# A decoder layer in fp32: self-attention by products of its weights, key squares summed on ScalarE, another order of the work in each step

**Profiler page.** How to read it: one execution, slowest core, us unless ns; L and a number is a source line. 1 busy time by engine, 2 the same in 40 slices (tenths; PEclk the granted TensorE clock), 3 DMA queues, 4 the chain that set the end, 5 groups by cost and what they waited for, 6 DMA issues and landing times.

```text
span 1634.5 us, 34749 instructions
## 1 busy us (share of the span) xinstructions
PE 1458.6 (89%) x9744; PEld 1205.3 (74%) x9744; DVE 1270.0 (78%) x3827; ACT 693.5 (42%) x1526; POOL 1060.8 (65%) x1023
## 2 busy tenths in 40 slices
PE   3799999999999989999999989458999999998685
PEld 2688888888888878888888878346777777776453
DVE  3688888888888888888888887445787887665586
ACT  3344444454443444444444443123444444443453
POOL 3457776776776766776776776436677777777221
PEclk8799999999999999999999999679999999999899
DMA  7332322322322311211211215858788877784896
GB/s 272 105 126 77 106 95 84 113 78 94 113 72 97 106 49 61 84 48 58 86 49 57 82 50 134 308 169 251 233 256 245 245 237 237 245 249 119 347 421 260
DMA packets 182291, 250.08 MB, mean 153 GB/s; under 512 B 30796, under 2 KB 158873, under 8 KB 177700
## 3 DMA queue, kind: packets, MB, share of 16 engines
q1 hardware_dynamic: 148500, 173.38, 33.7%
q0 software_dynamic: 27648, 69.28, 11.4%
q10 hardware_dynamic: 6032, 6.13, 1.1%
HBM read 138.03 MB, written 119.02 MB: 157 GB/s over the span
## 4 chain that ended last, share of the span: by engine, by line
PE 43%; DVE 30%; issue 10%; DMA 8%; POOL 4%; ACT 2%; SPq 1%; DVEq 0%; ACTq 0%; POOLq 0%
PE bank_g L1595 8%; PE bank_c L596 7%; PE bank_y L1614 5%; PE bank_x L1577 5%; DVE q_ss L1001 5%; DMA results<-expert_out_scratch 4%; PE bank_a L596 4%; PE bank_d L742 4%; PE bank_c L707 3%; PE bank_c L689 3%; DMA expert_out_scratch<-y,target 2%; DVE q_work L1024 2%; DVE o2t L931 2%; DVE q_work L1014 2%; DVE stage_b L1043 2%
## 5 line engine op out<-in xcount | busy, mean ns | idle before, releaser
L1536 POOL DMA_INDIRECT expert_out_scratch<-y,target x320 | 316.7, 990 | 124.2 <-issue 86.6
L556 POOL DMA_INDIRECT slot_scratch<-xrow x256 | 271.6, 1061 | 189.4 <-DVE xrow L1172 118.0
L596 PE MATMUL bank_c<-wq_w,x1t 128*128 128x512 f32 x768 | 189.7, 398 | 15.4 <-DVE q_work L1014 12.3
L1595 PE MATMUL bank_g<-gu,x_turned 128*128 (+1 forms) x1408 | 196.4, 283 | 6.0 <-issue 4.7
L742 PE MATMUL bank_d<-wo_w,o2t 128*128 128x256 f32 x1536 | 193.5, 286 | 2.0 <-DVE o2t L931 2.0
L742 PEld LDWEIGHTS bank_d<-wo_w,o2t 128*128 128x128 f32 x1536 | 187.7, 193 | 2.7 <-DVE o2t L931 2.7
L1595 PEld LDWEIGHTS bank_g<-gu,x_turned 128*128 128x128 f32 x1408 | 174.6, 195 | 17.9 <-issue 16.1
L501 POOL TENSOR_TENSOR q_rs<-q_ve,minus_half 128x8 f32<-128x8 f32 x64 | 137.4, 2146 | 76.7 <-DVE q_ve L1003 72.9
L1651 ACT ACTIVATE x_turned<-bank_x 128x512 f32<-128x512 f32 x176 | 105.1, 597 | 190.9 <-PE bank_x L1577 187.6
L596 PEld LDWEIGHTS bank_c<-wq_w,x1t 128*128 128x128 f32 x768 | 141.9, 190 | 53.5 <-DVE q_work L1014 21.3
L815 ACT ACTIVATE q_work<-q_work 128x512 f32<-128x512 f32 x128 | 80.6, 630 | 168.5 <-DVE q_work L1014 168.1
(11 more groups left out here) (237 smaller groups left out, 3219.7 us busy)
## 6 DMA issues: line engine op xcount, KB each, us to landing
x_rows<-slot_scratch SPq DMA_DIRECT2D x320, 136.0 KB
results<-expert_out_scratch SPq DMA_DIRECT2D x32, 1152.0 KB, 10.3
slot_scratch<-zeros SPq DMA_DIRECT2D x16, 816.0 KB, 4.5
dp<-in_down SPq DMA_DIRECT2D x161, 64.0 KB, 9.9
slot_scratch<-zeros SPq DMA_DIRECT2D x8, 1088.0 KB, 9.6
gu<-in_gate_up SPq DMA_DIRECT2D x11, 768.0 KB, 9.7
expert_out_scratch<-y,target POOLq DMA_INDIRECT x320
token_row_scratch<-xrow SPq DMA_DIRECT2D x32, 136.0 KB, 1.7
```

What stands on the lines that cost most here:

```text
L556: nc.gpsimd.indirect_dma_start(out=slot_d[:, :], out_offset=bass.IndirectOffsetOnAxis(ap=xrow[slot][:, SLOT8 + k:SLOT8 + k + 1].bitcast(U3 ...
L596: last = nc.tensor.matmul(target, left[a][:, c, :], right(b, c), start=(n == 0 and c == 0), stop=(n == len(PASSES) - 1 and c == C - 1))
L1536: nc.gpsimd.indirect_dma_start(out=y_d[:, :], out_offset=bass.IndirectOffsetOnAxis(ap=target[n % 8][:, j:j + 1], axis=0), in_=y[s % 4][:, ...
L1595: mm = nc.tensor.matmul(bank_g[:, s % 2, j * P:(j + 1) * P], xt[s % 2][:, j, c, :], w, start=(c == 0), stop=(c == C - 1))
```

**Timings so far.**

| what | before |
|---|---|
| time, median of 3 runs | 1638.33 us (1634.11 to 1643.78) |
| profiled execution | 1636.26 us, span 1634.5 us |
| PE busy | 1458.6 us (89% of the span) |
| VectorE (DVE) busy | 1270.0 us (78%) |
| GpSimd (POOL) busy | 1060.8 us (65%) |
| ScalarE (ACT) busy | 693.5 us (42%) |

**Reference program.**

```python
# self-attention
x_norm = (x - mu) / jnp.sqrt(var + EPS) * gamma + beta
q = x_norm @ qkv[:, :KEY]
k = x_norm @ qkv[:, KEY:2 * KEY]
v = x_norm @ qkv[:, 2 * KEY:]
scores = jnp.einsum('bsk,btk->bst', q, k) * scale
scores = jnp.where(causal[None], scores, -jnp.inf)
attn = jax.nn.softmax(scores, axis=-1)
out = (attn @ v) @ o_proj
return out + residual
...
x = _layernorm(x + _L0_attn_ref(x, ...), axis=-1)
# cross-attention: keys and queries are divided by their root mean square
q = (hidden_states @ Wq + bq)   # 16 heads of 128
k = (encoder_hidden_states @ Wk + bk)   # 4 heads of 128
q = _rmsnorm(q, qn_w)
k = _rmsnorm(k, kn_w)
...
```

**Patch.**

- Before the pipeline, TensorE multiplies weights with each other: Wq by the transpose of Wk, and half of Wv by `o_proj` (`fuse`). A tile is then projected once, by 512 columns, to x·Wq·Wkᵀ and x·Wv·Wo/2. The scores are the first half, turned, times the normalised tile itself, whose turned fp32 copy is kept (`xn_full`). The probabilities times the second half are the output of self-attention; the matmul with `o_proj` and its eviction are gone.
- The probabilities are turned as they come from the exponential. The division by their sum is done in the residual addition (`x1_add`), which forms half of the former sum and takes a quarter of the epsilon in the norm.
- The squares of the keys, before a GpSimd product and a VectorE reduction, are four ScalarE instructions that square and sum; VectorE keeps the small step after them.
- The stage lists of all four compute engines are reordered. The loads of expert weights at the end of the phase wait for other semaphores, and some buffers lie elsewhere; those edits and the list of semaphores are left out below.

```diff
-        qkv_w = [sb(f"qkv_w{n}", [P, C, 3 * D], F32R) for n in (HI, LO)]
-        x_g, x_n, v = (sb(name, [P, D]) for name in ("x_g", "x_n", "v"))
+        qkv_w = [sb(f"qkv_w{n}", [P, C, 2 * D], F32R) for n in (HI, LO)]
+        x_g, x_n = (sb(name, [P, D]) for name in ("x_g", "x_n"))
         qk = sb("qk", [P, 2 * D])
+        v = qk[:, D:2 * D]
...
-        qkt = sb("qkt", [P, 2 * C, P])
-        s1, p1, p1n, p1t = (sb(name, [P, P]) for name in ("s1", "p1", "p1n", "p1t"))
-        o1t = sb("o1t", [P, C, P])
+        tt = sb("tt", [P, C, P])
+        xnf = sb("xn_full", [P, C, P])
+        s1, p1, p1t = (sb(name, [P, P]) for name in ("s1", "p1", "p1t"))
...
 
-            def square_keys(t):
-                pool.wait_ge(sig["k_biased"], t + 1)
-                nc.gpsimd.tensor_tensor(k2s[:, :, :], k2[:, :, :], k2[:, :, :], ALU.mult).then_inc(sig["k_squared"], 1)
-
             def scale_queries(t):
                 pool.wait_ge(sig["q_rstd"], 2 * t + 2)
                 nc.gpsimd.tensor_tensor(q2s[:, half:, :], q2[:, half:, :],
...
@@ -562,9 +561,9 @@
             def step(a, b, c, d, e, f):
                 at(d, power_keys)
                 at(d, scale_keys)
+                at(c, power_h1)
                 at(d, scale_queries)
                 at(a, power_x)
-                at(c, power_h1)
                 at(a, scale_x)
                 at(d, bias_values)
                 for k in range(6):
@@ -573,7 +572,6 @@
                 for k in range(6, TOP_K):
                     at_slot(f, scatter, k)
                 at(c, power_queries, 0)
-                at(c, square_keys)
                 at(c, power_queries, 1)
 
             def far_pages_ready():
...
                 pe.wait_ge(sig["xn_lo"], t + 1)
-                product(bank_a[:, 1, :], xnt, lambda b, c: qkv_w[b][:, c, 0:2 * D]).then_inc(sig["qk_projected"], 1)
-                product(bank_a[:, 0, 0:D], xnt, lambda b, c: qkv_w[b][:, c, 2 * D:3 * D])\
-                    .then_inc(sig["v_projected"], 1)
+                product(bank_a[:, 1, :], xnt, lambda b, c: qkv_w[b][:, c, :]).then_inc(sig["qk_projected"], 1)
 
             def self_transpose(t):
                 pe.wait_ge(sig["qk_copied"], t + 1)
-                pe.wait_ge(sig["v_copied"], t + 1)
-                for c in range(2 * C):
+                for c in range(C):
                     last = nc.tensor.transpose(bank_a[:, 0, c * P:(c + 1) * P], qk[:, c * P:(c + 1) * P],
                                                identity[:, :])
                 last.then_inc(sig["qk_transposed"], 1)
...
@@ -622,31 +617,19 @@
             def self_score(t):
                 pe.wait_ge(sig["qkt_copied"], t + 1)
                 for c in range(C):
-                    last = nc.tensor.matmul(bank_a[:, 1, 0:P], qkt[:, c, :], qkt[:, C + c, :], start=(c == 0),
+                    last = nc.tensor.matmul(bank_a[:, 1, 0:P], tt[:, c, :], xnf[:, c, :], start=(c == 0),
                                             stop=(c == C - 1))
                 last.then_inc(sig["self_scored"], 1)
 
 
             def self_probs_transpose(t):
-                pe.wait_ge(sig["self_probs"], t + 1)
+                pe.wait_ge(sig["self_exp"], t + 1)
                 pe.wait_ge(sig["x1_lo"], t)
-                nc.tensor.transpose(bank_b[:, 0, 0:P], p1n[:, :], identity[:, :]).then_inc(sig["self_pt"], 1)
+                nc.tensor.transpose(bank_b[:, 0, 0:P], p1[:, :], identity[:, :]).then_inc(sig["self_pt"], 1)
 
             def self_attend(t):
                 pe.wait_ge(sig["self_pt_copied"], t + 1)
-                for c in range(C):
-                    last = nc.tensor.matmul(bank_b[:, 0, c * P:(c + 1) * P], v[:, c * P:(c + 1) * P], p1t[:, :],
-                                            start=True, stop=True)
-                last.then_inc(sig["self_out"], 1)
-
-            def self_output(t):
-                if isinstance(t, int) and t == 0:
-                    pe.wait_ge(sig["small_loaded"], 16 * SMALL)
-                pe.wait_ge(sig["self_ot"], t + 1)
-                for c in range(C):
-                    last = nc.tensor.matmul(bank_b[:, 0, 0:D], o1t[:, c, :], o_w[:, c, :], start=(c == 0),
-                                            stop=(c == C - 1))
-                last.then_inc(sig["self_proj"], 1)
+                nc.tensor.matmul(bank_b[:, 0, 0:D], p1t[:, :], v, start=True, stop=True).then_inc(sig["self_proj"], 1)
 
             def x1_transpose(t):
                 pe.wait_ge(sig["x1_normed"], t + 1)
...
@@ -773,17 +756,16 @@
                 at_slot(f, x2_transpose)
                 at(b, self_project)
                 at(f, route_score)
-                at(c, self_output)
                 at(b, self_transpose)
                 at(d, key_transpose)
-                at(d, query_transpose, 1)
                 at(b, self_score)
                 at(f, rank)
                 at(e, cross_attend, 1)
+                at(d, query_transpose, 1)
+                at(c, x1_transpose)
                 at(d, cross_score)
-                at(c, x1_transpose)
+                at(e, cross_output)
                 at(a, x_transpose)
-                at(e, cross_output)
                 at(c, query_project, 0)
                 at(c, query_project, 1)
                 at(c, query_project, 2)
@@ -794,7 +776,27 @@
                 at(c, value_project)
                 at(d, cross_attend, 0)
 
+            def fuse():
+                pe.wait_ge(sig["qkv_loaded"], 16)
+                for n, target in enumerate((bank_c[:, 0, :], bank_c[:, 1, :], bank_d[:, 0, :])):
+                    for k in range(C):
+                        for c in range(C):
+                            last = nc.tensor.transpose(target[:, k * D + c * P:k * D + (c + 1) * P],
+                                                       qkv_parts[:, c, n * D + k * P:n * D + (k + 1) * P], identity[:, :])
+                    last.then_inc(sig["fused_turned"], 1)
+                pe.wait_ge(sig["fused_copied"], 3)
+                pe.wait_ge(sig["o_loaded"], 16)
+                for c in range(C):
+                    for k in range(C):
+                        nc.tensor.matmul(bank_d[:, c, 0:D], turned[0][:, k, c * P:(c + 1) * P], turned[1][:, k, :],
+                                         start=(k == 0), stop=(k == C - 1))
+                    for k in range(C):
+                        last = nc.tensor.matmul(bank_d[:, c, D:2 * D], turned[2][:, k, c * P:(c + 1) * P], o_w[:, k, :],
+                                                start=(k == 0), stop=(k == C - 1))
+                last.then_inc(sig["fused_made"], 1)
+
             pe.wait_ge(sig["identity_made"], 1)
+            fuse()
             pipeline(pe, step)
 
...
@@ -815,7 +817,16 @@
                 nc.scalar.activation(q2s[:, 4 * g:4 * g + 4, :], q2[:, 4 * g:4 * g + 4, :], ACT.Square)\
                     .then_inc(sig["q_squared"], 1)
 
+            def square_keys(t):
+                act.wait_ge(sig["k_biased"], t + 1)
+                if not (isinstance(t, int) and t == 0):
+                    act.wait_ge(sig["k_transposed"], t)
+                for g in range(KV):
+                    last = nc.scalar.activation(k2s[:, g, :], k2[:, g, :], ACT.Square, accum_out=k2_ss[:, g:g + 1])
+                last.then_inc(sig["k_squared"], 1)
+
             def x_high(t):
+                copy("xn_full", flat(xnf[:, :, :]), bank_a[:, 0, 0:D], "xn_transposed", t + 1)
                 copy("xn_hi", flat(xnt[HI][:, :, :]), bank_a[:, 0, 0:D], "xn_transposed", t + 1)
                 if isinstance(t, int) and t == 0:
                     copy("wkv_hi", flat(wkv_w[HI][:, :, :]), kv_stage, "wkv_loaded", 32)
@@ -823,17 +834,11 @@
             def copy_qk(t):
                 copy("qk_copied", qk[:, :], bank_a[:, 1, :], "qk_projected", t + 1)
 
-            def copy_v(t):
-                copy("v_copied", v[:, :], bank_a[:, 0, 0:D], "v_projected", t + 1)
-
             def copy_qkt(t):
-                copy("qkt_copied", flat(qkt[:, :, :]), bank_a[:, 0, :], "qk_transposed", t + 1)
+                copy("qkt_copied", flat(tt[:, :, :]), bank_a[:, 0, 0:D], "qk_transposed", t + 1)
 
             def copy_self_probs(t):
                 copy("self_pt_copied", p1t[:, :], bank_b[:, 0, 0:P], "self_pt", t + 1)
-
-            def copy_self_out(t):
-                copy("self_ot", flat(o1t[:, :, :]), bank_b[:, 0, 0:D], "self_out", t + 1)
 
             def x1_high(t):
                 copy("x1_hi", flat(x1t[HI][:, :, :]), bank_b[:, 0, 0:D], "x1_transposed", t + 1)
...
@@ -887,16 +892,15 @@
 
             def step(a, b, c, d, e, f):
                 at(b, copy_qk)
-                at(b, copy_v)
                 at(f, route_exp)
                 at(b, copy_qkt)
                 at(d, copy_keys)
+                at(e, cross_out_high, 1)
                 at(d, copy_queries, 1)
-                at(e, cross_out_high, 1)
                 at(c, x1_high)
                 at(b, self_exp)
+                at(d, cross_exp)
```

(95 more changed lines are left out.)

**Predicted.** The prediction took TensorE to bound the attention phase, busy 174.69 of 180 us. Saving 74 us over 32 tiles, less 7 us for the product of the weights, gave about 66 us less: 1572 us, between 1546 and 1603 us.

**After the run.** The edit cost 13.1% of the run time.

The changed kernel takes 1856.99 us (median, 1848.81 to 1858.74) against 1640.08 us before: 1.1313 times as long, 95% interval 1.1289 to 1.1338. The forecast was 1572 us, between 1546 and 1603 us.

A forecast was written before the change was run, and what follows sets the result against it.

The forecast's parts named there:

- TensorE sets the pace: Attention phase, 300 to 480 us: TensorE, busy 174.69 of 180 us, is the limit, so what it no longer does counts first.
- The sum of what TensorE loses: Attention step: fewer projections, transposes and value-product work, no output matmul; 2.3 us of TensorE a step, 74 us over 32 tiles.
- The new order takes some waits off TensorE: Attention step: reordered lists take some waits between query biases, norms and transposes off TensorE; a step counted at about 28.0 us.
- The start: Before the first projection, TensorE nearly idle: the product of the weights costs some 7 us.
- The way to the other side: Attention: loop through VectorE, ScalarE's squares and GpSimd's powers lengthens a step by 0.3 us; about 1655 us; slower 0.04.

**Why the prediction was wrong.**

**The main cause.** A step of attention was set not by the sum of TensorE's work but by a loop of dependent work over all engines, which took 30.6 us in a step of the kernel before (30.2 on the mean): query transposes, scores, the output product, the next query products, VectorE's biases and sums, GpSimd's power and scaling, back to the transposes. The new order of the lists makes that loop about 34.7 us long, and the idle stretches that this opens on TensorE halve its clock for a time in each step, so that a step takes 37.0 us. With all lists back in their former order and everything else of the change kept, the kernel took 1655.6 us instead of 1857: the order accounts for 201 of the 217 us. Of the 6.7 us a step, some 4.5 are the longer loop (34.7, the mean of eight steps whose scores ran at full clock, less 30.2) and some 2.3 the clock (37.0 less 34.7), an estimate.

**"TensorE sets the pace" was the step that failed.** The forecast read 97% of busy time as the limit, so that less work on TensorE had to mean a shorter step. The time at which operands come says otherwise: in the trace before GpSimd finishes scaling the queries at 642.06 us and TensorE starts on them at 642.21 us, and the distance is no longer than 0.15 us in 21 of 22 steps. With only the products of weights the kernel took 1655.75 us, 1.0% more than before, and TensorE waited 1.26 us a step for that scaling; from the 16th to the 28th step the two kernels took 403.7 and 403.6 us, though TensorE had less to do. With 2.0 us of GpSimd's work left out of the loop, TensorE's own work unchanged, 1655.6 us became 1599.3 us.

**The sum of what TensorE loses was about right, and worth nothing.** Forecast 2.3 us a step, measured 2.0 us (4.74 less 2.77). It lies beside the wait for the powers and the scaling, so the 74 us that were forecast as gain did not come.

**"The new order takes some waits off TensorE" had the wrong sign.** The waits of TensorE went from 1.3 to 4.6 us a step. The order was read for the waits that it shortens, between query biases and products, and not followed around the loop: the second query transposes moved behind a part of the attention (2.36 us from the end of the scaling to their start, 0.15 before), the norm's power moved ahead of the queries' scaling on GpSimd (which waits 1.5 us for it), the second sum of squares moved back on VectorE (1.4 us). The lists of TensorE and ScalarE put back gave 1766.6 us, those of VectorE and GpSimd 1731.7 us.

**The clock was not in the forecast at all.** The trace before had one wait of 3.9 us on TensorE, followed by a stretch at half clock; the price of such waits could have been read there. By the Trainium skill, "TensorE: Matmul & The Clock Gate", section "HAM oscillation — how this bites in real kernels", a matmul kernel that waits for its next operands by DMA longer than it computes between two waits finds its clock halved again in every turn of its loop. This trace agrees that it happens in every turn, with 0.86 granted on the mean from 300 to 960 us against 1.00 before; but here the waits are for other engines, and the longest of an ordinary step is about 2 us.

**The start was underestimated, on a small term.** The product of the weights was put at 7 us. The first projection of a tile starts at 26.68 us instead of 15.47, 11.2 us later; the product begins only at 14.18 us, when its weights have come by DMA. By the first `wo` product 4.2 us of that are left with the weights alone (105.84 against 101.63 us), 16.7 in the full change.

**The way to the other side was named, at a far too small price.** The forecast allowed for a loop through VectorE, ScalarE's squares and GpSimd's powers, 0.3 us a step longer, about 1655 us in all, with a chance of 4% for slower. The step was 6.7 us longer, some 4.5 of it the loop, and ScalarE's squares have little to do with it: with them put back in the full change the kernel took 1842.2 us, and in the former order their place made no difference (1655.6 and 1655.75 us). That these two are the 1655 us of that forecast is chance: it was given for the full change with its new order, which took 1857 us.

**Why the weights alone cost 0.47 us a step.** Of the 14.6 us over 31 steps 8.2 fall into the first 15 and 6.3 into the last three. Both go with the clock: from 300 to 560 us it is 0.97 against 1.00, and in four of the eight whole steps there the part from the query transposes to the scores takes 4.2 us instead of 2.6; in the last three steps the 32 score matmuls once take 7.09 us, 3.76 before.

What stays open: why the clock falls behind the wait for the scaling in some of these steps and in none from 600 to 950 us, where the wait is the same; and how much of the 30.2 us VectorE would have held by itself. With the key scaling left out the step stopped at 29.1 us with waits for VectorE, so a second limit lies about 1 us below the first.

**What to carry to other kernels.**

In a software pipeline, find what a step is made of by following one operand around all engines until it meets itself, and compare that sum with the step, before trusting a busy share: work taken off the busiest engine pays only where it lies on that loop. When stages are reordered, price every exchange by what it adds to the loop, and expect that mending the longest wait alone moves it elsewhere: here it went from 2 us at the key transposes to 1.75 us at the query transposes with the time unchanged. Waits that return in every step can cost TensorE twice, once by themselves and once by the clock: 4.6 us of waits a step went with a clock of 0.86 here. With the residual addition put ahead of the choice of experts in the kernel before, TensorE waited 1.6 us a step for the logits and kept 0.99.

**What the runs showed of the hardware.**

A small VectorE instruction can stand still while GpSimd works: `chosen`, two operands of 64 columns from SBUF, in the kernel after and in the run with the choice of experts put first.

```profile
595.30 1.65 DVE L1102 TENSOR_TENSOR chosen<-rest,logits 128x64 bf16<-128x64 f32 x1
```

```profile
585.31 0.23 DVE L1102 TENSOR_TENSOR chosen<-rest,logits 128x64 bf16<-128x64 f32 x1
```

In the first, GpSimd's scaling of the queries runs from 594.96 to 596.87 us, and the instruction ends when that ends; in the second it runs later, from 587.55 us, and then the norm of the residual beside it takes 1.90 us instead of 0.40.

```profile
587.71 1.90 DVE L950 TENSOR_SCALAR x<-h,h_mv,h_rs 128x256 f32<-128x256 f32 x1 [0.75 <-POOL h_rs L504]
```

So the order of the lists also decides which of VectorE's instructions GpSimd holds up, and in the changed kernel it was one that TensorE waits for (4.6 us in 14 waits from 300 to 960 us). By the Trainium skill, "SBUF — State Buffer", section "Who interferes with whom", a VectorE instruction with two SBUF inputs contends with a GpSimd instruction that reads SBUF, and the later one blocks; the row of `chosen` agrees. The norm has one SBUF tensor and two scalars; the section lists `tensor_scalar` among the instructions that can contend with GpSimd, in some of their modes, and its 1.90 us agree.
